# A graph-attention layer with layernorm: where the first five blocks' deviations are computed, where one addition stands, and which engine scales one block

**Profiler page.** One profiled execution on the slowest core, in us unless ns is written; L12 is line 12 of the kernel. 1 busy time (PEld: TensorE's weight loads), 2 busy tenths in 40 slices (PEclk: granted clock), 3 DMA queues, 4 the chain that ended last, 5 costly groups with the idle time before them and its releaser, 6 DMA issues.

```text
span 338.5 us, 4823 instructions
## 1 busy us (share of the span) xinstructions
PE 319.3 (94%) x1652; PEld 170.5 (50%) x1652; DVE 248.9 (74%) x372; ACT 254.0 (75%) x420; POOL 279.7 (83%) x201
## 2 busy tenths in 40 slices
PE   6689999999999999999999999989999999999985
PEld 5445544545454445554555554444545465464554
DVE  3998876579567776479777478686878777787786
ACT  5857868668875978678968759776869579688575
POOL 2921269979999999999999999999998969789772
PEclk9999999999999999999999999999999999999999
DMA  7999864986497399977499988779999997833033
GB/s 212 415 384 420 350 254 79 330 367 249 83 340 322 62 261 349 296 308 302 132 275 331 233 373 284 205 271 251 402 218 362 254 375 202 287 56 67 2 114 135
DMA packets 63480, 86.43 MB, mean 255 GB/s; under 512 B 51552, under 2 KB 52320, under 8 KB 55264
## 3 DMA queue, kind: packets, MB, share of 16 engines
q1 hardware_dynamic: 63312, 86.06, 77.6%
q10 hardware_dynamic: 144, 0.07, 0.1%
HBM read 71.43 MB, written 2.10 MB: 217 GB/s over the span
## 4 chain that ended last, share of the span: by engine, by line
PE 61%; ACT 12%; DVE 11%; POOL 10%; issue 5%; POOLq 0%; DVEq 0%
PE S L923 16%; PE accX L1000 6%; PE accX L1011 6%; PE accX L1001 6%; PE accD L982 6%; PE accD L974 5%; PE accD L976 5%; PE TZ L947 5%; POOL DL L420 4%; DVE M L764 4%; ACT S L511 4%; POOL XSL L401 3%; ACT S L513 2%; PE accD L960 2%; ACT XH L520 2%
## 5 line engine op out<-in xcount | busy, mean ns | idle before, releaser
L420 POOL TENSOR_TENSOR DL<-M,DH 128x1024 f16<-128x1024 f32 x64 | 136.5, 2132 | 5.8 <-ACT DH L535 2.6
L511 ACT ACTIVATE S<-S,scale 128x1024 f32<-128x1024 f32 x72 | 78.4, 1089 | 54.1 <-PE S L923 54.1
L755 DVE SCALAR_TENSOR_TENSOR M<-S,M 128x1024 f32<-128x1024 f32 x56 | 68.3, 1220 | 51.7 <-ACT S L513 51.6
L764 DVE SCALAR_TENSOR_TENSOR M<-S,M 128x1024 f32<-128x1024 f32 x72 | 87.4, 1215 | 15.6 <-ACT S L513 15.5
L513 ACT ACTIVATE S<-S 128x1024 f32<-128x1024 f32 x72 | 72.6, 1008 | 2.3
L413 POOL CAST DH<-M 128x1024 f16<-128x1024 f32 x52 | 54.0, 1038 | 23.0 <-DVE M L764 20.6
L923 PE MATMUL S<-xhi 128*128 128x512 f16 x144 | 54.7, 380 | 6.3 <-DVE M L764 4.6
L401 POOL TENSOR_TENSOR XSL<-M,XSH 128x1024 f16<-128x1024 f32 x24 | 51.3, 2137 | 5.1 <-ACT XSH L528 5.1
L923 PE MATMUL S<-xlo,xhi 128*128 128x512 f16 x144 | 54.6, 379 | 0.0
L923 PE MATMUL S<-xhi,xlo 128*128 128x512 f16 x144 | 54.6, 379 | 0.0
L974 PE MATMUL accD<-DH,vH 128*128 128x512 f16 x128 | 48.5, 379 | 1.4 <-POOL DH L413 1.4
(11 more groups left out here) (128 smaller groups left out, 352.4 us busy)
## 6 DMA issues: line engine op xcount, KB each, us to landing
M<-in_adj SPq DMA_DIRECT2D x64, 1024.0 KB, 7.7
xrow<-in_x SPq DMA_DIRECT2D x8, 256.0 KB, 5.0
xT<-in_xt SPq DMA_DIRECT2D x8, 256.0 KB, 7.0
out<-xrow SPq DMA_DIRECT2D x7, 256.0 KB, 2.0
XH<-XSH SPq DMA_TRANSPOSE x12, 4.3
XL<-XSL SPq DMA_TRANSPOSE x12, 4.4
out<-xrow SPq DMA_DIRECT2D x3, 64.0 KB, 1.5
wrow<-in_wt SPq DMA_DIRECT2D x1, 64.0 KB, 3.6
```

What stands on the lines that cost most here:

```text
L420: nc.gpsimd.tensor_tensor(DL[t.d % 2][:, part, :], M[slot(t.tileD)][:, part, :], DH[t.d % 2][:, part, :], ALU.subtract).then_inc(s_LD, 1)
L511: nc.scalar.activation(half, half, ACT.Tanh, scale=scale[:, :]).then_inc(s_tanh, 1)
L755: nc.vector.scalar_tensor_tensor(tile, S[:, part, :], PSCALE, tile, ALU.mult, ALU.mult) \
L764: nc.vector.scalar_tensor_tensor(tile, S[:, part, :], PSCALE, tile, ALU.mult, ALU.mult) \
```

**Timings so far.**

| | before |
|---|---|
| median of three runs | 340.41 us |
| the profiled execution | 340.23 us |
| its span in the trace | 338.5 us |
| TensorE matmul busy | 319.3 us (94%) |
| GpSimd busy | 279.7 us (83%) |
| ScalarE busy | 254.0 us (75%) |
| VectorE busy | 248.9 us (74%) |
| granted TensorE clock | 0.998 of full speed |
| share of the chain that ended last | TensorE 61%, ScalarE 12%, VectorE 11%, GpSimd 10% |

**Computes.**

```python
y = jnp.linalg.norm(x, axis=-1, keepdims=True)
A = x @ x.T / (y @ y.T)
A = jnp.tanh(A * b / 8.0) * 8.0
A = jnp.exp(A) * adj
A = A / jnp.sum(A, axis=-1, keepdims=True)
h = x + (A @ x) @ W.T + bias
m = jnp.mean(h, axis=-1, keepdims=True)
v = jnp.var(h, axis=-1, keepdims=True)
return (h - m) / jnp.sqrt(v + 1e-5)
```

**Patch.** Five things are changed. The first five deviations are taken by ScalarE's root (`deviation`), behind the last unit's exponentials and the load of the root's table, and VectorE takes one reciprocal of them at step UNITS. The bit pattern and the Newton steps (`rstd_of_first_blocks`) are gone, and so is ScalarE's pass that fed them. The addition of unit 33's result to block 6 (`add_X`, formerly at the top of step UNITS, behind both masks of the last unit) stands between these two masks. Block 4 is multiplied by its reciprocal deviation on ScalarE (`product`), in four activations ahead of the last block's variances, and no longer on GpSimd, which is left with six products. SyncE stores the blocks in the order 0, 1, 2, 4, 3, 5, and 7 behind two chunks of block 6.

```diff
 # SyncE
-            for n, K in enumerate(ORDER[0:NB - 1]):
-                if n == NB - 2:
+            for n in (0, 1, 2, LATE - 1, 3, 5, 6):
+                if n == 6:
                     store_chunk(0)
                     store_chunk(1)
-                sp.wait_ge(s_oP, n + 1)
-                sp.dma_start(out[:, block_of(K), :], y[:, block_of(K), :]).then_inc(s_out, 16)
+                if n == LATE - 1:
+                    sp.wait_ge(s_oA, 1)
+                elif n < LATE:
+                    sp.wait_ge(s_oP, n + 1)
+                else:
+                    sp.wait_ge(s_oP, n)
+                rows = block_of(ORDER[n])
+                sp.dma_start(out[:, rows, :], y[:, rows, :]).then_inc(s_out, 16)
 # GpSimd
-            for n in range(NB - 1):
-                if n < LATE:
-                    pool.wait_ge(s_early, 11)
-                else:
-                    pool.wait_ge(s_rstd, n - LATE + 1)
+            for n in (0, 1, 2, 3, 5, 6):
+                pool.wait_ge(s_rstd, max(1, n - LATE + 2))
 # ScalarE
-                if g == UNITS - 2:
-                    done = slice(0, C * LATE)
-                    act.wait_ge(s_ssy, LATE)
-                    nc.scalar.activation(std[:, done], var[:, done], ACT.Identity, scale=1.0 / D, bias=epsc[:, :]) \
-                        .then_inc(s_spread, 1)
-            act.wait_ge(s_ssy, LATE)
+            def product(n):
+                K = ORDER[n]
+                act.wait_ge(s_rstd, 1)
+                for m in range(C * K, C * K + C):
+                    done = nc.scalar.activation(y[:, m, :], y[:, m, :], ACT.Copy, scale=rstd[:, m:m + 1])
+                done.then_inc(s_oA, 1)
+
+            deviation(slice(0, C * LATE), LATE)
             variance(5)
             deviation(block_of(ORDER[5]), 6)
+            product(LATE - 1)
             variance_of_chunk(0)
 # VectorE
-            def rstd_of_first_blocks():
...
             for g in range(STEPS):
                 t, p1, p2, p3 = unit(g), unit(g - 1), unit(g - 2), unit(g - 3)
-                if p3 is not None and p3.pair:
+                if p3 is not None and p3.pair and g < UNITS:
                     add_X(p3)
+                if g == UNITS:
+                    reciprocal_of_std(slice(0, C * LATE), 1)
                 if p2 is not None and p2.closes and p2.g < UNITS - 1:
                     add_D(p2)
-                if g == UNITS - 1:
-                    rstd_of_first_blocks()
                 if g in FINISH:
                     residual(FINISH[g])
                 for h in range(2):
@@ -840,6 +826,8 @@
                         masked_X(t, h)
                     if t is not None:
                         masked_D(t, h)
+                    if g == UNITS - 1 and h == 0:
+                        add_X(p2)
```

More of the change, by code:

```diff
@@ L167, in adj_attention_layernorm @@
         s_oC = sem("s_oC")
-        s_early = sem("s_early")
-        s_spread = sem("s_spread")
+        s_oA = sem("s_oA")
         s_oP = sem("s_oP")
@@ L876, in scaled_chunk @@
                 nc.vector.tensor_scalar(y[:, m, :], y[:, m, :], rstd[:, m:m + 1], None, ALU.mult).then_inc(s_oC, 1)
-            reciprocal_of_std(block_of(ORDER[5]), 1)
+            reciprocal_of_std(block_of(ORDER[5]), 2)
             residual_of_chunk(0)
@@ L882, in _ @@
             scaled_chunk(0)
-            reciprocal_of_std(block_of(ORDER[6]), 2)
+            reciprocal_of_std(block_of(ORDER[6]), 3)
             residual_of_chunk(2)
```

**Predicted.** VectorE was taken to set the end before the change, TensorE's gapless matmuls the last stage after it. 1.25 us gained less 0.3 us given back is 0.95 us, forecast 339.4 us, range 338.9 to 340.1 us.

**Effect.** Change in run time: -0.31%.

The changed kernel takes 339.49 us (median of 12 runs, 339.18 to 339.91) against 340.55 us for the kernel before, run beside it (340.26 to 340.93): 1.06 us less, a ratio of 0.9969 with a 95% interval of 0.9961 to 0.9977. The profiled execution took 339.54 us, its span is 337.8 us (before 338.5), and the granted TensorE clock is 1.0 of full speed.

The account below looks back on a forecast made before the run.

Parts of the forecast that it names:

- What bounds the end: End of the kernel before: VectorE sets it, its Newton chain from 321.26 to 324.7 us; TensorE idles 1.09 us.
- 3.4 us off VectorE's path: VectorE ahead of the last stage: without these, TensorE's matmuls bind and the stage begins near 327.55 us, 1.25 us earlier.
- The addition: Block 6's addition on VectorE, between the last masks: waits for the aggregation ending at 325.1, done by 325.8 us.
- What is given back: Block 6's chunk scalings at the end: the first waits some 0.4 us inside a later GpSimd product; 0.3 us off.
- The way to the other side: Last scalings, variances and stores: delays cost 2 us against 1.25 gained, ending at 341.2 us; slower by over 0.2%: 0.06.

**Why the prediction was right.**

- **What bounds the end.** The prediction said that VectorE set the end of the kernel before, by the chain of Newton steps ahead of the last residual and masks, while TensorE stood idle for 1.09 us ahead of its last stage, the aggregation of block 6 chunk by chunk. Taking that chain off VectorE is the main cause of the measured 1.06 us (a ratio of 0.9969, interval 0.9961 to 0.9977): with its eleven instructions alone put back as idle work, TensorE again stood idle for 1.14 us there, and the kernel took 341.25 us, 1.76 us more than the changed one. Neither of the other parts carries the gain when it alone is taken back. With the addition put back behind both masks the kernel took 339.26 us, and with block 4's product back on GpSimd and the stores in their old order 339.66 us; neither is to be told from the changed kernel's 339.49 us.
- **Why 3.4 us off VectorE's path bring 1.25 us.** The prediction said that TensorE's gapless stream takes over, and that the last stage can start 1.25 us earlier. Measured from the last unit's first cosine matmul the last stage starts at 8.67 us instead of 9.92: 1.25 us. Much of the freed time became VectorE's new wait for TensorE's finish of block 5 (1.40 us), and the last mask then ended 0.58 us before TensorE reached the last stage. That TensorE holds it is shown by leaving four matmuls out of its stream, on top of a version that reads the last chunks from PSUM: the last stage came at 8.19 us instead of 8.66, 0.10 us behind the mask.
- **The addition.** The prediction placed block 6's addition on VectorE's path, between the masks, without giving the move a price of its own. It has none in the time: put back behind both masks, the addition ended 0.75 us before TensorE needed it (327.53 against 328.28 us in that run), and the last stage started at 8.66 us.
- **What is given back: the term that was mis-sized.** The prediction said that GpSimd's products, which now start about 2.5 us later, make the first scaling of block 6 wait 0.4 us, and took off 0.3 us. The wait itself came as forecast: the scaling took 0.69 us in place of 0.29. But only 0.16 us was lost from the last stage to the last scaling (7.39 us before, 7.55 after). The sum: 0.40 us for the first scaling and 0.10 us for the second (0.66 for 0.56), less 0.14 and 0.09 us by which VectorE had waited for ScalarE behind the scalings before, less 0.11 us as TensorE's first chunk goes faster without an idle time ahead of it (1.11 us to the next matmul group, 1.22 before). 1.25 - 0.16 = 1.09 us in the trace, 1.06 us at the medians, where the prediction had 0.95.
- **The forecast time.** That it came so close, 339.4 us against 339.49, is in part luck. From the 340.41 us it started at, 0.95 us less is 339.46; the kernel before took 340.55 us in the comparison, and this made up for the larger gain.
- **The way to the other side.** The prediction's strongest case against itself was that each of the last scalings waits for a product, ScalarE's product of block 4 delays the last variances and the last stores queue. Only the first two scalings waited, ScalarE's product ended 0.13 us before the first chunk's variance began (329.71 and 329.84 us), and the last chunk's store took 1.99 us from its issue to the end of the span as before. The first wait can grow, however: in the run with the Newton instructions put back, GpSimd's products began at 328.88 us and the first scaling took 1.08 us.

**What to carry to other kernels.**

When work leaves the engine that sets a stage, count the gain only up to the next engine's stream: here 3.4 us of VectorE's time were worth 1.25, and the trace of before already showed the limit, in TensorE's last matmuls without gaps. Work on the same engine that is moved within that slack, such as the addition here, brings nothing. And a step that starts later on another engine, such as GpSimd's products, has to be followed to where it overlaps the end: reading one operand from PSUM took VectorE's scalings out of its way and brought the last one forward by 0.47 us, though each then takes 0.35 us where it took 0.29 alone.

**What the runs showed of the hardware.**

- VectorE's multiplication of a 128x128 tile by a column, from SBUF to SBUF, waits for the end of a running GpSimd product: it took up to 1.08 us (with the Newton instructions put back) instead of 0.29. From PSUM to SBUF it doesn't wait (0.35 us, all four). The Trainium skill, "VectorE: DVE Perf Modes", section "Mode 2×_2P — use both read ports for one tensor", names such an operation with all operands in SBUF as one that takes both read ports, and excludes PSUM from it. The traces agree, with these 1.08 and 0.35 us.
- The shift that began the Newton chain fell under the same wait, by its ends: it took 1.24 us before the change, until 0.04 us behind the end of GpSimd's subtraction at 322.46 us, and 1.42 us in the run with it put back, until 0.03 us behind the subtraction's end at 322.34 us; the next instruction of the same shape took 0.18 us. So over 1 us of the chain's 3.4 us was a wait for GpSimd. No run took the subtraction away.
- GpSimd's seven products in a row, without a gap, didn't keep VectorE out: with block 4's product back on GpSimd, the waiting multiplication came in at the end of the running one and took 0.69 us.
- TensorE's first pair of matmuls of the last stage took 0.46 to 0.49 us after an idle time, even one of 0.23 us, and 0.39 us without. The granted clock was 1.00 of full speed in these stretches.
- The root's table behind the last exponentials cost ScalarE 1.31 us in the changed kernel, from the end of the last exponential (325.33 us) to the first use of the root (326.64 us), and the change needed no further load, as this one stood there before.
